# Context of batch 0 in four pieces, memsets behind the LayerNorm, L0 attention in units of 8 heads with MoE steps between

## The chip, the cores and the metric

The kernel runs on 1 core of one Trainium2 chip. The metric is the time of one execution on the device in microseconds (us), lower is better; the median of several runs is compared. Five engines work in parallel, each with its own in-order program: TensorE (PE in the profile; PEld is its weight load), VectorE (DVE), ScalarE (ACT), GpSimd (POOL) and SyncE (SP), which here issues all DMA transfers. They wait for each other through semaphores. SBUF is the working memory of 128 partitions; PSUM has 8 banks of 128 x 512 floats, and matmuls write only there.

## The reference, cut to what matters

The input x is 4 batches x 128 rows x 128 features, the context 4 x 2048 x 128. Two layers follow each other, everything in float32:

```python
x = x + L0_xattn(layernorm(x), ctx, ctx, Wq, Wk, Wv, mask)      # one head, 2048 keys, masked softmax
x = x + L0_attn(layernorm(x), kernel, WO)                       # 16 heads of 64, 128 keys
x = x + L0_ffn(layernorm(x), gate_w, gate_b, w1, b1, w2, b2)    # 8 experts, 2 picked for each row
x = x + L1_xattn(ctx, layernorm(x), Wq, Wk, Wv, lambdas)        # 32 half heads, differential
x = x + L1_attn(layernorm(x), ...)                              # linear attention and a feed-forward
x = x + L1_ffn(layernorm(x), ...)                               # 32 experts, 8 picked, 2 shared
```

For the stage that the change is about, with batch b, head h, s and t rows:

```python
q, k, v = (einsum('bsm,hmd->bhsd', x, kernel[i]) for i in range(3))
attn = softmax(einsum('bhsd,bhtd->bhst', q, k) * scale)         # 16 heads, 128 x 128 each
out = einsum('bhst,bhtd->bhsd', attn, v)                        # then all heads times WO
```

## The kernel before, in words

Each engine's program is written out by hand in its own block; the order in which instructions stand there is the order in which the engine runs them, and each wait holds back all that stands behind it on that engine.

**Front.** SP issues x, six raw weights (lines 504 to 507), the context of batch 0 as one load of 1 MB, the mask of batch 0, the contexts of batches 1 to 3 (line 524) and small loads. DVE makes the LayerNorm's statistics and the four xn steps (line 433) once POOL has the inverse root (line 478). POOL then fills two score buffers (`scores0`, line 644). PE multiplies and transposes the raw weights (lines 1325 to 1329), transposes xn (484), projects it (1333) and waits for DVE's copy into aux_t (838). Only then come the 16 context transposes of batch 0 (1344, in four groups, each copied by ACT at line 686) and the scores of batch 0 (1368). The masked copy (853) needs scores, mask and filled buffer. After that the batches of the cross attention run in a pipeline: transposes for batch b+1 beside the projections of batch b.

**L0 attention.** PE projects queries and keys for all batches in 8 pairs of heads (1416, 1420) over banks 0 to 3, ACT and DVE copy them out (732, 901). Then, for each of the four batches, the steps take all 16 heads at a time: scores into banks 0 to 3 (1429), maximum and its scaling on DVE (919, 922), 16 exps on ACT (754), reciprocal and normalising on DVE (926, 928), 16 transposes on PE in four groups (1537), four copies on ACT (736), 32 weighing matmuls (1555) into banks 4 and 6, copy on DVE (934), output projection (1452), addition to x (944). The values of all batches are projected ahead of the loop (1440, 1444, copies 941). The scores of batch b+1 wait for all exps of batch b, as they share banks. Only one batch is in flight between scores and weighing; x of batch b is added at the start of turn b+1.

**First MoE, batch 0.** Its steps stand between those of the attention: row norm (455 to 474, the inverse root on POOL, 469), gate logits (1468), gates (950 to 969), hidden layers in four parts (1479) with ReLUs (976), transposed gates (1488), eight experts (1504) with weighted additions on DVE (989, 994). Parts 0 to 2 of the hidden layers run in turns 2 and 3, the last and all experts behind the attention. Then come 8 warm-up matmuls (498), the next row norm (statistics at 455) and the queries of the L1 attention (1512), whose long loop (scores 1649, exps 774, weighing 1667) holds the batches 1 to 3 of the MoE between its steps.

**Also near.** POOL waits for the last value projection, then fills `spread_q` (662) and writes 12 pieces of it (666), and only then makes the row norms' roots (469). ACT waits for all stored key parts before the first exps, as the probabilities take their place. SP waits for the attention's scores before it loads `k_square` (line 581).

## Time and profile before

| | us |
|---|---|
| median of 3 runs (lowest, highest) | 564.13 (563.11, 565.72) |
| profiled execution, time | 568.12 |
| profiled execution, span | 566.3 |
| PE busy in the span | 487.4 (86%) |
| ACT busy | 347.1 (61%) |
| DVE busy | 202.5 (36%) |
| POOL busy | 53.2 (9%) |

All rows come from the profiled execution. Its times count from the span's start. A timeline row merges like instructions: start, length from first to last, engine, line, what is written and read, how many, and in brackets how long the engine had been idle and what released it. The granted clock (PEclk) is the share of PE's full clock in a stretch; its two levels are 1.2 and 2.4 GHz, 0.50 and 1.00.

### The profile page before, as it was taken

To read this page: it belongs to the slowest core of one execution; us is meant where nothing else is said; L and a number is where in the kernel's file an instruction comes from. 1 tells how busy PE (TensorE), PEld (TensorE's weight loads), DVE (VectorE), ACT (ScalarE), POOL (GpSimd) and SP (SyncE) were. 2 spreads that over 40 slices of the span, in tenths; PEclk is the share of its full clock that TensorE was granted. 3 is DMA by queue.
4 is the path that set the end of the run, shared out by engine and by line. 5 is a ranking of instruction groups with operands and counts; after the bars stand their busy time and mean duration, and the time that the engine had idled before them with its cause. 6 is when DMAs were issued, how large, how long until landed. Compare 5 with 4: busy or idle time off the path is not lost.

```text
span 566.3 us, 9115 instructions
## 1 busy us (share of the span) xinstructions
PE 487.4 (86%) x3713; PEld 248.4 (44%) x3713; DVE 202.5 (36%) x552; ACT 347.1 (61%) x546; POOL 53.2 (9%) x76
## 2 busy tenths in 40 slices
PE   5988987897766679999799998999989997668697
PEld 2566665543655643443144432444232222345336
DVE  4235325248554352214022240313314101644852
ACT  1356455225663019989799799988999994213420
POOL 4044244103000000000000000000000000000000
PEclk8699999999997879999799999999999999779989
DMA  7774494796000008050700407022199000000000
GB/s 233 185 187 136 163 350 170 260 237 135 2 1 0 2 2 176 1 113 16 153 2 10 104 16 154 1 65 48 34 213 141 2 1 5 1 1 1 0 1 19
DMA packets 35783, 47.26 MB, mean 83 GB/s; under 512 B 12188, under 2 KB 26264, under 8 KB 35096
## 3 DMA queue, kind: packets, MB, share of 16 engines
q1 hardware_dynamic: 35736, 46.62, 32.2%
q8 instruction: 31, 0.51, 0.4%
q14 instruction: 16, 0.13, 0.1%
HBM read 32.19 MB, written 14.42 MB: 82 GB/s over the span
## 4 chain that ended last, share of the span: by engine, by line
PE 56%; DVE 17%; ACT 13%; issue 6%; DMA 4%; SPq 1%; POOL 1%; POOLq 0%; DVEq 0%; ACTq 0%
PE ps L1667 14%; PE ps L1649 7%; ACT k_parts L774 6%; PE ps L1504 4%; PE ps L1479 4%; PE ps L1368 3%; PE ps L1385 3%; PE ps L1793 3%; DMA wide<-q_rep 2%; PE ps L1821 2%; ACT work L700 2%; DVE k_parts L928 2%; DVE x_res L994 2%; DVE max L858 2%; PE ps L1686 1%
## 5 line engine op out<-in xcount | busy, mean ns | idle before, releaser
L774 ACT ACTIVATE k_parts<-ps 128x1024 f32<-128x1024 f32 x256 | 240.4, 1090 | 22.6 <-PE ps L1649 22.5
L1667 PE MATMUL ps<-k_parts,v 128*32 128x512 f32 x1024 | 138.1, 612 | 4.3 <-DVE weights L1076 3.3
L1649 PE MATMUL ps<-wide,work 48*128 48x256 bf16 x1024 | 85.2, 274 | 9.9 <-DMA wide<-q_rep 5.1
L1649 PEld LDWEIGHTS ps<-wide,work 48*128 48x128 bf16 x1024 | 36.3, 94 | 82.8 <-ACT k_parts L774 62.2
L1667 PEld LDWEIGHTS ps<-k_parts,v 128*32 128x32 f32 x1024 | 20.2, 108 | 32.9 <-issue 24.4
L498 PE MATMUL ps<-ident_h 128*128 128x512 bf16 x114 | 29.4, 412 | 4.0 <-POOL ident_h L640 2.6
L976 DVE TENSOR_SCALAR wide<-ps,b_cols 128x128 f32<-128x128 f32 x64 | 18.0, 345 | 37.6 <-PE ps L1479 37.6
L1076 DVE COPY weights<-ps 128x512 f32<-128x512 f32 x8 | 5.5, 690 | 65.9 <-PE ps L1667 65.9
L469 POOL TENSOR_TENSOR rstd<-var_eps,minus_half 128x1 f32<-128x1 f32 x8 | 4.3, 543 | 253.2 <-DVE var_eps L459 253.2
L1479 PEld LDWEIGHTS ps<-xn_t,k_parts 128*128 128x128 f32 x128 | 17.2, 199 | 24.0 <-issue 13.6
L754 ACT ACTIVATE k_parts<-ps,nmax 128x128 f32<-128x128 f32 x64 | 22.4, 407 | 5.8 <-DVE nmax L922 5.8
L1479 PE MATMUL ps<-xn_t,k_parts 128*128 128x128 f32 x128 | 22.5, 306 | 3.1 <-DVE wide L976 2.4
L1504 PE MATMUL ps<-k_parts,wide 128*128 128x128 f32 x128 | 21.4, 314 | 3.4 <-DVE x_res L994 3.2
L1504 PEld LDWEIGHTS ps<-k_parts,wide 128*128 128x128 f32 x128 | 17.7, 212 | 14.8 <-issue 7.5
L1358 PEld LDWEIGHTS ps<-small_w,wide 128*128 128x128 f32 x128 | 16.3, 191 | 15.7 <-ACT v L693 12.4
L736 ACT COPY k_parts<-ps 128x512 f32<-128x512 f32 x16 | 8.9, 587 | 23.1 <-PE ps L1537 23.1
L1358 PE MATMUL ps<-small_w,wide 128*128 128x128 f32 x128 | 17.4, 279 | 6.3 <-ACT v L693 6.3
L489 ACT COPY xn_t<-ps 128x512 f32<-128x512 f32 x4 | 2.3, 585 | 31.3 <-PE ps L484 31.3
L498 PEld LDWEIGHTS ps<-ident_h 128*128 128x128 bf16 x114 | 11.8, 107 | 18.5 <-issue 6.1
L994 DVE SCALAR_TENSOR_TENSOR x_res<-ps,small_w,x_res 128x128 f32<-128x128 f32 x32 | 11.2, 351 | 23.6 <-PE ps L1504 22.4
L1793 PE MATMUL ps<-xn_t,k_parts 128*128 128x512 f32 (+1 forms) x36 | 18.7, 650 | 0.6 <-DVE work L1308 0.6
L650 POOL TENSOR_TENSOR k_parts<-weights,k_parts 128x512 bf16<-128x512 f32 x16 | 18.5, 1158 | 1.3
(247 smaller groups left out, 630.0 us busy)
## 6 DMA issues: line engine op xcount, KB each, us to landing
key_rep<-k_parts SPq DMA_DIRECT2D x24, 512.0 KB, 6.3
work<-key_rep SPq DMA_DIRECT2D x64, 192.0 KB, 5.5
work<-in_mask_BxS_ik SPq DMA_DIRECT2D x4, 1024.0 KB, 6.0
wide<-key_rep SPq DMA_DIRECT2D x1, 2048.0 KB, 12.8
q_rep<-weights SPq DMA_DIRECT2D x24, 64.0 KB, 2.0
wide<-q_rep SPq DMA_DIRECT2D x6, 192.0 KB, 3.8
k_parts<-in_L_ffn_w SPq DMA_DIRECT2D x1, 1024.0 KB, 5.6
k_parts<-in_L_ffn_W_gate_up SPq DMA_DIRECT2D x2, 512.0 KB, 7.3
```

Of the source, the lines that this page charges most:

```text
L498: nc.tensor.matmul(ps[:, bank, :].rearrange("p (a c) -> p a c", a=4), ident_h[:], ident_h[:].unsqueeze(1).to_broadcast([P, 4, P]), start=T ...
L650: nc.gpsimd.tensor_tensor(k_parts[:, 2, n * BANK:(n + 1) * BANK], k_left[:, n % 2, :], k_parts[:, 1, n * BANK:(n + 1) * BANK], ALU.subtract)\
L754: ex = nc.scalar.activation(probs1[b % 2][:, h, :], ps[:, h // 4, (h % 4) * S:(h % 4 + 1) * S], ACT.Exp, bias=nmax1[:, b, h:h + 1], scale= ...
L774: nc.scalar.activation(probs_d[:, at:at + 2 * BANK], ps[:, bank:bank + 2, :].rearrange("p k c -> p (k c)"), ACT.Exp, scale=SCALE1).then_in ...
L976: r = nc.vector.tensor_scalar(h0_t[:, i, :], ps[:, SIDE_BANK, (i % 4) * S:(i % 4 + 1) * S], b1_cols[:, i:i + 1], 0.0, ALU.add, ALU.max)
L994: nc.vector.scalar_tensor_tensor(x[:, b, :], ps[:, SIDE_BANK, at:at + D], gates0[:, b, e:e + 1], x[:, b, :], ALU.mult, ALU.add)\
L1358: mm = nc.tensor.matmul(ps[:, 3, c * P:(c + 1) * P], ctx_t[:, (4 * n + c) * P:(4 * n + c + 1) * P], wv1_t, start=True, stop=True)
L1479: mm = nc.tensor.matmul(ps[:, SIDE_BANK, (i % 4) * S:(i % 4 + 1) * S], w1_0[:, i // HC0, i % HC0, :], xn_t[:, b * S:(b + 1) * S], start=Tr ...
L1504: mm = nc.tensor.matmul(ps[:, SIDE_BANK, at:at + D], h0_t[:, HC0 * e + i, :], w2_0[:, e, i, :], start=(i == 0), stop=(i == HC0 - 1))
L1649: mm = nc.tensor.matmul(ps[:, 2 * (u % NBUF) + half, i * QW:(i + 1) * QW], key_ring[rows, g, c * P:(c + 1) * P], q_rows[b % 2][rows, g * Q ...
L1667: mm = nc.tensor.matmul(ps[32 * i:32 * (i + 1), SUM_BANK, :].rearrange("p (h c) -> p h c", h=2), v1[:, at_v:at_v + 32], probs[:, :, i % 2, :],
L1793: mm = nc.tensor.matmul(ps[0:rows, 2 + i + 3 * (m % 2), :], gate_up[:, i, m * P:m * P + rows], xn_t[:], start=True, stop=True)
```

## The change

The context of batch 0 is loaded by four transfers of a quarter each, with a semaphore each. Its first two groups of transposes stand before and behind the transposes of xn, the other two behind the projection. POOL fills the score buffers after the four xn steps. The raw weights' products go to banks 5 and 7.

The L0 attention works in units h of 8 heads (batch h // 2, half h % 2), each with two score banks. The order of PE, DVE and ACT is written out unit by unit: scores of later units ahead of the transposes and the weighing of earlier ones, value projections and their copies spread over the first five units, and all steps of the first MoE for batch 0 between the later units. Query and key projections use banks 4 to 7, and the scores of unit 0 come after four of the eight pairs. The constants on DVE move behind unit 6. After the experts 4 warm-ups remain of 8. Three pairs of semaphores become one pair.

```diff
-            for b in range(B):
+            for j in range(GB):
+                sp.dma_start(ctx_sb[:, 4 * j:4 * j + 4, :], ctx_d[0][:, 4 * j:4 * j + 4, :]).then_inc(ctx_piece[j], 16)
+            load_mask(0)
+            for b in range(1, B):
                 sp.dma_start(ctx_sb[:, b * KC:(b + 1) * KC, :], ctx_d[b]).then_inc(ctx_loaded[b], 16)
-                if b == 0:
-                    load_mask(0)
...
-            sp.wait_ge(s1_mm, B)
+            sp.wait_ge(s1_mm, 2 * B)
...
             norm_gpsimd(pool, 0)
+            pool.wait_ge(ln_xn, B)
             for b in range(2):
                 nc.gpsimd.memset(scores0[b], -99999.0).then_inc(s0_fill, 1)
...
-            for j in range(GB):
+            context_group(0)
+            norm_scalar(act, 0)
+            for j in range(1, GB):
                 context_group(j)
...
+            def exps_heads(h, quarters=(0, 1)):
+
+                b, k = h // 2, h % 2
+                act.wait_ge(s1_max, 2 * h + 2)
+                if h >= 4:
+                    act.wait_ge(p1_trans, 2 * (h - 3))
+                for s in [8 * k + 4 * quarter + j for quarter in quarters for j in range(4)]:
+                    ex = nc.scalar.activation(probs1[b % 2][:, s, :], ps[:, s // 4, (s % 4) * S:(s % 4 + 1) * S],
+                                              ACT.Exp, bias=nmax1[:, b, s:s + 1], scale=SCALE0,
+                                              accum_out=sum1[:, b, s:s + 1])
+                if 1 in quarters:
+                    ex.then_inc(s1_exp, 1)
...
+            for i in range(5):
+                queries0_out(i)
             act.wait_ge(k_stored, 16 * B * len(PAIRS_QK))
...
+            exps_heads(0, (0,))
+            queries0_out(5)
+            exps_heads(0, (1,))
+            queries0_out(6)
+            queries0_out(7)
+            for h in range(2 * B):
+                if h + 1 < 2 * B:
+                    exps_heads(h + 1)
+                if h == 5:
                     gate_exps(0)
...
+                probs1_out(h)
...
+            def max_heads(h):
+                b, half = h // 2, slice(8 * (h % 2), 8 * (h % 2) + 8)
+                dve.wait_ge(s1_mm, h + 1)
+                nc.vector.tensor_reduce(max1[:, b, half], ps[:, 2 * (h % 2):2 * (h % 2) + 2, :].rearrange("p k (h c) -> p (k h) c", c=S),
                                         AX.X, ALU.max).then_inc(s1_max, 1)
-                dve.wait_ge(s1_max, 2 * b + 1)
-                nc.vector.tensor_scalar_mul(nmax1[:, b, :], max1[:, b, :], -SCALE0).then_inc(s1_max, 1)
-
...
+            def normalise(h):
+                b, half = h // 2, slice(8 * (h % 2), 8 * (h % 2) + 8)
+                dve.wait_ge(s1_exp, h + 1)
+                nc.vector.reciprocal(rsum1[:, b, half], sum1[:, b, half]).then_inc(s1_norm, 1)
+                dve.wait_ge(s1_norm, 2 * h + 1)
+                nc.vector.tensor_tensor(probs1[b % 2][:, half, :], probs1[b % 2][:, half, :],
+                                        rsum1[:, b, half].unsqueeze(2).to_broadcast([P, HEADS // 2, S]), ALU.mult)\
                   .then_inc(s1_norm, 1)
...
-            def heads_out(b):
-                dve.wait_ge(h1_mm, b + 1)
-                nc.vector.tensor_copy(heads_t.rearrange("p (k i) c -> p k (i c)", k=2), ps[:, 4:8:2, :])\
-                  .then_inc(h1_ready, 1)
-
-            max_heads(0)
-            for b in range(B):
-                for i in range(2):
-                    dve.wait_ge(v0_mm, 2 * b + i + 1)
-                    nc.vector.tensor_copy(v0[:, b, BANK * i:BANK * (i + 1)], ps[:, 4 + i, :]).then_inc(v0_ready, 1)
+            def heads_out(h):
+                dve.wait_ge(h1_mm, h + 1)
+                nc.vector.tensor_copy(heads_t[:, 4 * (h % 2):4 * (h % 2) + 4, :],
+                                      ps[:, 6, :].rearrange("p (i c) -> p i c", c=S)).then_inc(h1_ready, 1)
+
+            def values0_out(m):
+                bank = 6 + m % 2 if m < 4 else 7
+                dve.wait_ge(v0_mm, m + 1)
+                nc.vector.tensor_copy(v0[:, m // 2, BANK * (m % 2):BANK * (m % 2 + 1)], ps[:, bank, :]).then_inc(v0_ready, 1)
...
+            for i in range(4):
+                keys0_out(i)
+            max_heads(0)
+            for i in range(4, PAIRS):
+                keys0_out(i)
+            normalise(0)
+            max_heads(1)
+            values0_out(0)
+            values0_out(1)
+            max_heads(2)
+            normalise(1)
+            values0_out(2)
+            values0_out(3)
+
+            max_heads(3)
+            heads_out(0)
+            values0_out(4)
+            normalise(2)
+            values0_out(5)
+
+            max_heads(4)
+            heads_out(1)
+            values0_out(6)
+            normalise(3)
+            values0_out(7)
+            add_heads(0)
+            row_norm_stats(dve, 0, 0)
+
+            max_heads(5)
+            row_norm_vector(dve, 0, 0)
+            heads_out(2)
+            normalise(4)
+            row_norm_out(dve, 0, 0, SIDE_BANK)
+
+            max_heads(6)
+            scores_of_gates(0)
+            heads_out(3)
+            normalise(5)
+            relus(0, 0)
+            add_heads(1)
+
+            max_heads(7)
+            heads_out(4)
+            relus(0, 1)
+            normalise(6)
+            scale_gates(0)
+            relus(0, 2)
+
+            heads_out(5)
+            relus(0, 3)
+            normalise(7)
+            gates_out(0)
+            add_heads(2)
+            add_experts(0, 0)
+
+            heads_out(6)
+            constants()
+            add_experts(0, 1)
+            heads_out(7)
+            add_experts(0, 2)
             add_heads(B - 1)
-            relus(0, 3)
-            gates_out(0)
-            add_experts(0, 0)
-            add_experts(0, 1)
-            add_experts(0, 2)
             row_norm_stats(dve, 0, 1)
...
             def transpose_group(n):
-                if n % GB == 0:
+                if n < GB:
+                    pe.wait_ge(ctx_piece[n], 16)
+                elif n % GB == 0:
                     pe.wait_ge(ctx_loaded[n // GB], 16)
...
+            transpose_group(0)
+            norm_tensor(pe, 0)
+            transpose_group(1)
+            pe.wait_ge(front_ready, 2)
+            pe.wait_ge(ln_done, 1)
+            nc.tensor.matmul(ps[:, 4, :], wqk0, xn_t[:], start=True, stop=True).then_inc(front_mm, 1)
+            for n in range(2, GB):
+                transpose_group(n)
             pe.wait_ge(qk_ready, 1)
             for b in range(B + 1):
                 for j in range(GB):
-                    if b < B:
+                    if 1 <= b < B:
                         transpose_group(GB * b + j)
                     if b >= 1:
...
+            def scores_heads(h):
+
+                b, k = h // 2, h % 2
+                if b == 0:
+                    pe.wait_ge(q0_ready, 4 * (k + 1))
+                    pe.wait_ge(k0_ready, 4 * (k + 1))
+                else:
+                    pe.wait_ge(s1_exp, h - 1)
+                for i in range(4 * k, 4 * k + 4):
                     for odd in range(2):
                         rows = slice(DH * odd, DH * (odd + 1))
-                        mm = nc.tensor.matmul(ps[:, 2 * odd + i // 4, (i % 4) * S:(i % 4 + 1) * S],
+                        mm = nc.tensor.matmul(ps[:, 2 * k + odd, (i % 4) * S:(i % 4 + 1) * S],
                                               q0_t[rows, i, b * S:(b + 1) * S], k0_t[rows, i, b * S:(b + 1) * S],
                                               start=True, stop=True)
                 mm.then_inc(s1_mm, 1)
...
+            def transpose_heads(h):
+
+                b, k = h // 2, h % 2
+                pe.wait_ge(s1_norm, 2 * h + 2)
+                for i in range(2):
+                    if h >= 1:
+                        pe.wait_ge(p1_ready, 2 * (h - 1) + i + 1)
+                    for c in range(4):
+                        tr = nc.tensor.transpose(ps[:, 4 + i, c * S:(c + 1) * S],
+                                                 probs1[b % 2][:, 8 * k + 4 * i + c, :], ident[:])
+                    tr.then_inc(p1_trans, 1)
...
+            def weigh_heads(h):
+
+                b, k = h // 2, h % 2
+                pe.wait_ge(p1_ready, 2 * h + 2)
+                pe.wait_ge(v0_ready, min(2 * B, max(4, h + 1)))
+                if h >= 1:
+                    pe.wait_ge(h1_ready, h)
+                if h >= 2 and h % 2 == 0:
+                    pe.wait_ge(x_done, B + h // 2)
...
+            def values0(m):
+
+                bank = 6 + m % 2 if m < 4 else 7
+                if m >= 2:
+                    pe.wait_ge(v0_ready, m - 1 if m < 4 else m)
+                nc.tensor.matmul(ps[:, bank, :], xn_t[:, m // 2 * S:(m // 2 + 1) * S],
+                                 w_qkv[:, 2, BANK * (m % 2):BANK * (m % 2 + 1)], start=True, stop=True).then_inc(v0_mm, 1)
...
+            for i in range(4):
+                project0(i)
+            scores_heads(0)
+            for i in range(4, PAIRS):
+                project0(i)
+            scores_heads(1)
+            values0(0)
+            transpose_heads(0)
+            values0(1)
+            scores_heads(2)
+            values0(2)
+            values0(3)
+
+            scores_heads(3)
+            weigh_heads(0)
+            values0(4)
+            transpose_heads(1)
+            values0(5)
+
+            scores_heads(4)
+            weigh_heads(1)
+            values0(6)
+            transpose_heads(2)
+            values0(7)
+            project_heads(0)
+
+            scores_heads(5)
+            weigh_heads(2)
+            transpose_heads(3)
+            pe.wait_ge(v0_ready, 2 * B)
+            norm_row(0, 0)
+
+            scores_heads(6)
+            gate_logits(0)
+            weigh_heads(3)
+            transpose_heads(4)
+            hidden(0, 0)
+            project_heads(1)
+
+            scores_heads(7)
+            weigh_heads(4)
+            hidden(0, 1)
+            transpose_heads(5)
+            hidden(0, 2)
+
+            weigh_heads(5)
+            hidden(0, 3)
+            transpose_heads(6)
+            turn_gates(0)
+            project_heads(2)
+            for e in range(3):
+                expert(0, e)
+
+            weigh_heads(6)
+            transpose_heads(7)
+            for e in range(3, 7):
+                expert(0, e)
+            weigh_heads(7)
+            expert(0, 7)
             project_heads(B - 1)
-            hidden(0, 3)
-            turn_gates(0)
-            for e in range(E0):
-                expert(0, e)
-            keep_warm(8, 0)
+            keep_warm(4, 0)
             norm_row(0, 1)
```

## Rows read from the trace of the kernel before

**Rows 1.** windows: stretch, us, busy us (x) of PE, PEld, DVE, ACT, POOL; PEclk, DMA

```profile
12.00:20.00 8.00, 6.54 (x20) 3.84 (x19) 0.69 (x1) 2.34 (x4) 0.00 (x0) 0.50 1.05 302
109.47:124.35 14.88, 13.97 (x32) 6.03 (x33) 5.68 (x10) 4.68 (x8) 0.00 (x0) 1.00 0.89 268
124.35:175.00 50.65, 36.86 (x355) 28.06 (x355) 30.95 (x54) 29.29 (x142) 5.67 (x14) 1.00 0.24 52
...
194.00:204.00 10.00, 6.79 (x26) 5.18 (x26) 3.79 (x13) 0.00 (x0) 0.43 (x1) 0.50 0.00 1
```

**Rows 2.** timeline, the front and two later instances: start us, us, engine, line

```profile
4.30 0.87 SPq L524 DMA_DIRECT2D wide<-in_ctx  x1
...
5.92 3.69 POOL L644 MEMSET work<- 128x2048 f32 x2
6.00 3.76 DVE L433 TENSOR_SCALAR xn<-x_res,mean_var,rstd 128x128 f32<-128x128 f32 x4 [1.15 <-POOL rstd L478]
...
7.01 10.22 SPq L524 DMA_DIRECT2D wide<-in_ctx  x3
...
13.28 0.69 DVE L838 COPY aux_t<-ps 128x512 f32<-128x512 f32 x1 [3.52 <-PE ps L1333]
...
14.03 3.76 PE L1344 MATMUL ps<-ident,wide 128*128 128x128 f32 x16 [0.78 <-DVE aux_t L838]
...
18.46 5.98 PE L1368 MATMUL ps<-wide,aux_t 128*128 128x512 f32 x8 [0.68 <-ACT wide L686]
...
24.28 0.60 PE L1344 MATMUL ps<-ident,wide 128*128 128x128 f32 x4
...
36.80 3.67 PE L1368 MATMUL ps<-wide,aux_t 128*128 128x512 f32 x8 [0.26 <-ACT work L708]
...
107.24 1.11 DVE L433 TENSOR_SCALAR xn<-x_res,mean_var,rstd 128x128 f32<-128x128 f32 x4 [1.13 <-POOL rstd L478]
```

**Rows 3.** DMA issues of 0 to 5 us: xcount, KB each, us to landing

```profile
x_res<-in_x SPq DMA_DIRECT2D x1, 256.0 KB, 2.7
...
wide<-in_ctx SPq DMA_DIRECT2D x1, 0.5 KB, 6.7
```

**Rows 4.** context loads issued in 6.5 to 8.2 us: time to landing

```profile
DMA to landing us min/median/max: 10.4/11.7/12.9
```

**Rows 5.** the six loads of raw weights, line 507: issues, and time to landing

```profile
L507 SPq DMA_DIRECT2D k_parts<-in_L_xattn_Wq x2: 432/460/489, 1.2 to 3.6; - x2
...
DMA to landing us min/median/max: 2.1/2.2/2.4
```

**Rows 6.** lines of 109 to 205 us: xcount | busy us, mean ns | idle before

```profile
L928 DVE TENSOR_TENSOR k_parts<-k_parts,rsum 128x2048 f32<-128x2048 f32 x4 | 9.2, 2291 | 0.1
L919 DVE TENSOR_REDUCE max<-ps 128x16 f32<-128x2048 f32 x4 | 9.1, 2285 | 1.1 <-PE ps L1429 1.1
L736 ACT COPY k_parts<-ps 128x512 f32<-128x512 f32 x16 | 8.9, 587 | 23.1 <-PE ps L1537 23.1
...
L1429 PE MATMUL ps<-wide 64*128 64x128 f32 x128 | 8.2, 278 | 2.0 <-DVE wide L901 0.9 <-DVE wide L941 0.8 <-ACT k_parts L754 0.4
...
L1452 PE MATMUL ps<-weights,wide 128*128 128x128 f32 x64 | 8.0, 278 | 4.3 <-DVE wide L934 4.3
```

**Rows 7.** timeline around the attention and its end

```profile
113.80 0.39 SPq L558 DMA_DIRECT2D k_parts<-in_L_ffn_w  x1
...
135.46 2.66 POOL L662 MEMSET weights<- 128x3072 bf16 x1 [28.25 <-PE ps L1444]
...
138.18 2.46 POOL L666 COPY weights<-ident_h 128x64 bf16<-128x64 bf16 x12
...
148.37 0.55 POOL L469 TENSOR_TENSOR rstd<-var_eps,minus_half 128x1 f32<-128x1 f32 x1 [7.72 <-DVE var_eps L459]
...
202.79 0.29 DVE L455 BATCH_NORM_STATS2 stats<-x_res 128x6 f32<-128x128 f32 x1
```

**Rows 8.** window of line 754 alone, the 16 exps of batch 2

```profile
153.82:159.51 5.69, 5.69 (x32) 1.00 0.00 1
```

More of the change, by code:

```diff
@@ L255, in build_program @@
         ctx_loaded = [sem(f"ctx_loaded{b}") for b in range(B)]
+        ctx_piece = [ctx_loaded[0]] + [sem(f"ctx_piece{j}") for j in range(1, GB)]
         mask_loaded = sem("mask_loaded")
@@ L1410, in _, with project0 @@
             pe.wait_ge(qkv0_loaded, 16)
-            pe.wait_ge(cols_ready, 1)
+            pe.wait_ge(front_ready, 3)
             pe.wait_ge(ln_done, 2)
-            for i in range(PAIRS):
+            def project0(i):
                 if i >= 2:
                     pe.wait_ge(q0_ready, i - 1)
-                nc.tensor.matmul(ps[:, i % 2, :], w_qkv[:, 0, 2 * DH * i:2 * DH * (i + 1)], xn_t[:],
+                nc.tensor.matmul(ps[:, 4 + i % 2, :], w_qkv[:, 0, 2 * DH * i:2 * DH * (i + 1)], xn_t[:],
                                  start=True, stop=True).then_inc(q0_mm, 1)
@@ L1446, in _ @@
-            pe.wait_ge(v0_ready, 2 * B)
+            def transpose_heads(h):
+                b, k = h // 2, h % 2
+                pe.wait_ge(s1_norm, 2 * h + 2)
+                for i in range(2):
+                    if h >= 1:
[4 more added lines that the diff above has]
+                    tr.then_inc(p1_trans, 1)
@@ new lines, in weigh_heads @@
+            def weigh_heads(h):
[6 more added lines that the diff above has]
+                    pe.wait_ge(x_done, B + h // 2)
+                for i in range(4 * k, 4 * k + 4):
+                    for odd in range(2):
+                        at = (8 * k + 4 * odd + i % 4) * S
+                        head = 2 * i + odd
+                        mm = nc.tensor.matmul(ps[DH * odd:DH * (odd + 1), 6, (i % 4) * S:(i % 4 + 1) * S],
+                                              v0[:, b, head * DH:(head + 1) * DH], probs1_t[b % 2][:, at:at + S],
+                                              start=True, stop=True)
+                mm.then_inc(h1_mm, 1)
```

184 lines of the change are left out of this document (40 added, 144 removed).

## The prediction

> **What bounds the kernel now.** I read the windows by stage first, since the change touches two stages: the front up to the scores of batch 0 (about 24 us), and the L0 attention with the first MoE behind it, from its first projection at 109.5 to the row statistics of batch 0 at 202.8, 93.3 us. PE is neither idle nor full there: 13.97 of 14.88 us in the projections, but 36.86 of 50.65 after them, and from 194 to 204 the granted clock is at the lower of its two levels, 0.50 [rows 1]. So no engine bounds this stage; a round trip does. Scores, maximum, exps, normalise, transposes, copies and weighing of one batch follow each other, and while ACT or DVE works on all 16 heads PE waits. In the front the timeline shows a chain: xn on DVE, transposes, projection, copy of aux_t, and only then the transposes of the context at 14.03, released by aux_t [rows 2]. From 12 to 20 PE runs at 0.50 too [rows 1]. What comes behind each stage (cross attention, the long L1 attention, the tail) isn't edited; it starts earlier by what the stage before it gains.
>
> **The front, part by part.** *Memsets.* The two fills of scores0 run on POOL from 5.92 for 3.69 us, and the four xn steps beside them take 3.76 us; the same four steps take 1.11 us where POOL is quiet [rows 2]. With the fills put behind xn they end at 6.00 + 1.11 = 7.1 instead of 9.76. The fills then run 7.1 to 10.9; the first masked copy needs half of the scores of batch 0, which will not be there before 15, so they cost nothing.
>
> *Four pieces.* SP issues the context of batch 0 at 4.30 and it lands 6.7 us later, at 11.0; the load of x, as large as one piece, lands 2.7 us after issue [rows 3]. A first piece then lands at 7.0 to 8.2 and the last at about 11 as before, because the bytes are the same. I take 8.2. PE: four transposes cost 0.6 us at the full clock [rows 2], so 8.2 to 8.9; xn's transposes to 9.6, ACT's copy to 10.3, the second group beside it; the wqk0 projection to 11.4 and DVE's copy of aux_t (0.7) to 12.1, with groups 2 and 3 beside them to 12.7, their copies to 13.3. The scores of batch 0 then start at 13.3, not 18.46, and take 3.67 us where the clock was full instead of 5.98 [rows 2]: end 17.0, before 24.4. The next thing PE needs is the context of batch 1. Its load was issued at 7.01 and landed 10.4 us later [rows 4], at 17.4. Three more issues now stand ahead of it on SP, 0.46 us each by the small loads [rows 5], so 17.4 to 18.8; with the DMA engines full in that stretch (1.05 [rows 1]) I take 18.0. The mask's load keeps its place ahead of that one, so it isn't the last. PE's first transposes for batch 1 began at 24.28 [rows 2]. **Front: 24.3 - 18.0 = 6.3 us**; the bounds are 3.4 (PE stays at the lower clock: wqk0 2.0, eight transposes 1.9, scores 5.98, end 20.9) and 6.9 (the context at 17.4).
>
> *Against it:* pieces could each pay x's 2.7 us one after another: the last at 4.30 + 10.8 = 15.1, scores 16.3 to 20.0, gain 4.3. The Trainium skill speaks for that (DMA: Bandwidth & Descriptors, sections "Anatomy of one DMA" and "Measured"): a fixed cost of about 2 us for each transfer, and the advice to batch to 1 MiB. By the trace such transfers overlap: six weights of 64 KB, issued within 1.2 to 3.6 us, each landed 2.1 to 2.4 us after its own issue [rows 5].
>
> **The attention.** Prices from the lines of this stage [rows 6], each halved for 8 heads: scores 8.2 / 8 = 1.03 on PE, maximum 9.1 / 8 = 1.14 plus 0.2 for its scaling, normalise 9.2 / 8 = 1.15 plus 0.25 for the reciprocal (estimates, under the 0.29 of a 128x128 step [rows 7]; these two small ones now run twice as often, 4 x 0.45 = 1.8 us more on DVE), weighing, as many matmuls as the scores, 1.0, two copies on ACT 8.9 / 8 = 1.1, output projection 2.0 a batch. A value copy is as large as that of aux_t, 0.69, and four ReLUs as large as four xn steps, 1.1 [rows 2]. Other 128x128 matmuls on PE by L1452's 0.125 each and a release: 8 transposes 1.1, hidden 1.15, three experts with bias 1.75, four 2.0. Exps: 16 heads 5.69 [rows 8], so 8 take 2.9. A value projection takes 0.9 (0.86 is the pitch that 32 matmul pieces, two a projection, in 13.97 us give [rows 1]).
>
> *Work after the projections:* PE 7 scores 7.2, 8 values 7.2, 8 transposes 8.8, 8 weighings 8.0, 4 projections 8.2, 4 hidden 4.6, experts 4.3, small ones 0.9: 49.2 us. DVE: 7 maxima 9.4, 8 normalises 11.2, 16 copies 11.0, four ReLUs 4.4, and about 10 for the MoE's other steps, additions and constants: 46. ACT: 7 x 2.9 + 8 x 1.1 = 29. So PE could be the bound now, at 49.
>
> *The chain in the new order,* each step after the last wait of its engine, times as before without the front's gain:
> - Projections, cut by two scores: 109.5 to 126.15. Before, scores began at 124.35. PE waits about 0.8 us twice for the last key copy. ACT's wait for the stored keys comes after five copies, at 120; it ended by 113.80, when the load behind it was issued [rows 7]: nothing.
> - DVE, back to back (normalise 0, maximum 1, two value copies, maximum 2, normalise 1, two copies): 9.25, to 135.4; the weighing of unit 0 waits for that last copy, as it shares its bank.
> - PE back to back (weigh 0, transposes 1, scores 4, weigh 1, transposes 2, values 4 to 7): 8.95, to 144.35.
> - POOL waits for the last value matmul and then fills and writes spread_q: 2.66 + 2.46. The row norm of batch 0 stands behind it on POOL (0.55 more): 5.85, to 150.2. Before, the filling began at 135.46 and POOL then sat idle for 7.7 us until the row norm [rows 7]; here the norm's wait for POOL makes it 1.4 us late.
> - DVE row norm, heads 2, normalise 4, copy: 2.85, to 153.05.
> - PE gate logits, weigh 3, transposes 4, hidden 0: 3.6; projection of batch 1, scores 7, weigh 4: 4.1; hidden 1 and its ReLUs 2.35; DVE normalise 6, gate scaling, ReLUs 3.2: to 166.3.
> - PE hidden 3, transposes 6, gates, projection of batch 2, experts 0 to 2: 6.45; weigh 6, transposes 7, experts 3 to 6, weigh 7: 5.1; DVE's sums, heads 7, the last projection and its addition 3.7: to 181.6.
>
> The statistics follow at 181.6, before at 202.79 [rows 7]. **Attention: 21.2 us less.** The bounds: 27 if only PE's 49.2 counts (126.15 + 49.2 = 175.4), nothing or a loss if the order stalls (below). The constants on DVE (1.3 us) move into a wait for PE; four warm-ups fewer stand beside the row norm; without that cover they could only save. SP's wait for 8 score units ends at 160 in place of 161, and the load behind it isn't due for 50 us. Semaphore merges and bank numbers cost nothing: the instructions stay.
>
> **Sum.** 6.3 + 21.2 = 27.5, less 0.5 for hand-offs not listed: 27. Against the profiled execution's 568.12 that is 541; it stood 4.0 above the median of 564.13, so the median goes to **537**.
>
> **The rivals.**
> - *The round trip is hidden only in part* (0.17). DVE has 46 us of work in 55, in a fixed order with the MoE steps between, and ACT takes the exps of unit h+1 ahead of the copies of h, so a late maximum delays transposed copies twice. For it: in the list DVE releases PE several times. Against: no wait of PE in it exceeds 1.5 us. Half the gain: 564.1 - 6.3 - 10.6 = 547.
> - *The front gains little* (0.12): pieces one after another, or the lower clock: 3.4 to 4.3, so 539 to 540.
> - *Slower: PE falls to the lower clock through the whole attention* (0.05). Place: 126 to 181, many short bursts between waits. In 194 to 204 the clock was 0.50 with PE busy 6.79 of 10 us [rows 1]. PE's 49.2 us would be 98, the end 126.15 + 98 = 224, so 21.7 us later: 564.1 - 6.3 + 21.7 = 579. It decides from the point where PE's work passes 76.6 us (202.8 - 126.15), a mean clock of 0.64. Against: PE is busy 49 of 55 us, more than in 124 to 175, where 36.86 of 50.65 kept 1.00 [rows 1].
> - *It doesn't do what it says* (0.02): the units run one after another because each next unit's scores wait for the exps of the one before in the same banks, gains and extra fixed costs cancelling: about 562.
>
> **How the numbers follow.** The forecast, 537, holds 0.64. The range runs from 531 (6.9 and 26.5) to 548 (the first rival); what is left out is the slow rival, no change, and little else. A measurement of this kernel can tell about 0.5%, 2.8 us. Faster by more: 0.64 + 0.17 + 0.12, 0.93; within: 0.02; slower: 0.05.
>
> **What would show it.** xn's four steps at about 1.1 us; scores of batch 0 begin at 13 to 14; batch 1's first transposes at 18, released by the DMA. Row statistics of batch 0 at 175 (181.6 - 6.3); POOL's row norm right behind its spread copies, DVE waiting for it; granted clock 1.00 from 120 to 176 and PE busy near 90% there. Wrong: PE idle for over 2 us at a time in that stretch with DVE as releaser; a clock of 0.50 in it; or a later stage that doesn't move by the same amount.

## The result and the profile after

The changed kernel took **540.62 us** (539.05 to 542.97, 4 runs) beside 564.92 of the kernel before on the same chip: ratio 0.9566, 95% interval 0.9506 to 0.9626. Run again later, on another chip, it took 537.72 us (536.54 to 539.94, 6 runs) beside 565.17: 0.9545 (0.9493 to 0.9596). The first profiled execution took 542.97, with a span of 540.9; that of the second, called the rerun below, has a span of 535.5. A run over 1.5% above the fastest of its kernel counts as slow, and is left out below where single runs are compared.

The marks of the change in the timeline of the first profile, one row for each:

```profile
5.93 1.12 DVE L431 TENSOR_SCALAR xn<-x_res,mean_var,rstd 128x128 f32<-128x128 f32 x4 [1.15 <-POOL rstd L476]
...
7.11 3.55 POOL L644 MEMSET work<- 128x2048 f32 x2 [1.21 <-DVE xn L431]
...
7.73 0.74 PE L1391 MATMUL ps<-ident,wide 128*128 128x128 f32 x4
...
12.64 3.67 PE L1415 MATMUL ps<-wide,aux_t 128*128 128x512 f32 x8 [0.82 <-ACT wide L685]
...
18.01 0.66 PE L1391 MATMUL ps<-ident,wide 128*128 128x128 f32 x4 [1.70 <-DMA wide<-in_ctx]
...
104.57 1.10 PE L1472 MATMUL ps<-xn_t,weights 128*128 128x512 f32 x2 [0.77 <-ACT xn_t L487]
...
178.53 0.28 DVE L453 BATCH_NORM_STATS2 stats<-x_res 128x6 f32<-128x128 f32 x1
```

Against [rows 2]: the xn steps are down from 3.76 to 1.12 us, the scores of batch 0 start at 12.64 and not 18.46, and take 3.67 instead of 5.98, and batch 1 starts at 18.01 instead of 24.28. PE waits 1.70 us there for the context of batch 1. The row statistics that end the attention stage come at 178.53 instead of 202.79 [rows 7].

The windows of that stage alone, from the first L0 projection to those statistics (columns as in [rows 1]), in the profile of before, the first of after, and the rerun:

```profile
109.47:202.79 93.32, 69.32 (x504) 49.95 (x505) 47.49 (x90) 36.41 (x155) 5.67 (x14) 0.91 0.27 71
```

```profile
104.57:178.53 73.96, 67.24 (x504) 49.05 (x505) 49.65 (x111) 36.14 (x155) 5.34 (x14) 0.95 0.33 82
```

```profile
102.82:173.66 70.84, 64.12 (x504) 46.11 (x505) 49.36 (x110) 36.04 (x155) 5.34 (x14) 1.00 0.36 93
```

PE runs 504 matmuls in all three. What is not PE busy was 93.32 - 69.32 = 24.0 us and is 6.7 in both profiles of after: 17.3 us of PE's idle time are gone. The rest is the granted clock: 0.91 over the stage before, 0.95 and 1.00 after, and with it PE's busy time falls from 69.32 to 67.24 and 64.12. DVE's work grew by 2 us and lies beside PE. The profile of before is an execution at a low clock: with the same attention, the kernel of the first experiment below ran this stage in 90.46 us at 0.98, with 24.5 us of PE not busy. So the idle time is the kernel's, and about 2.9 us of the difference to before (93.32 - 90.46) are the clock of one execution.

The whole span of the rerun is 30.8 us shorter than before (566.3 - 535.5): 6.65 up to the first projection, 22.48 in the stage, 1.7 behind it. In the first profile it is 25.4: 4.90, 19.36 and 1.1. The two profiles of one kernel differ by 5.4 us, and they do so in a few places only. One is in the stage itself; here its timeline, first profile:

```profile
140.08 2.66 POOL L662 MEMSET weights<- 128x3072 bf16 x1 [37.82 <-PE ps L1530]
142.81 2.17 POOL L666 COPY weights<-ident_h 128x64 bf16<-128x64 bf16 x12
144.94 0.55 POOL L467 TENSOR_TENSOR rstd<-var_eps,minus_half 128x1 f32<-128x1 f32 x1
...
145.52 0.35 DVE L462 TENSOR_SCALAR xn<-x_res,mean_var,rstd 128x128 f32<-128x128 f32 x1 [1.05 <-POOL rstd L467]
...
146.02 0.30 PE L1549 MATMUL ps<-ident,xn 128*128 128x128 f32 x1 [1.07 <-DVE xn L462]
...
148.10 0.59 PE L1554 MATMUL ps<-gate_w,xn_t 128*128 128x8 f32 x2 [0.69 <-DVE xn_t L472]
148.62 1.98 PE L1520 MATMUL ps<-k_parts,wide 128*64 128x128 f32 x16
150.53 1.97 PE L1503 MATMUL ps<-ident,k_parts 128*128 128x128 f32 x8
```

and the same rows in the rerun:

```profile
143.19 0.55 POOL L467 TENSOR_TENSOR rstd<-var_eps,minus_half 128x1 f32<-128x1 f32 x1
...
144.27 0.30 PE L1549 MATMUL ps<-ident,xn 128*128 128x128 f32 x1 [1.07 <-DVE xn L462]
...
146.34 0.39 PE L1554 MATMUL ps<-gate_w,xn_t 128*128 128x8 f32 x2 [0.68 <-DVE xn_t L472]
146.66 1.09 PE L1520 MATMUL ps<-k_parts,wide 128*64 128x128 f32 x16
147.69 1.09 PE L1503 MATMUL ps<-ident,k_parts 128*128 128x128 f32 x8
```

The waits are the same to 0.01 us: PE idles 1.07 us for the row norm, whose root stands in POOL's queue behind the fill and the copies of `spread_q`, and 0.69 for the gate logits. In the first profile the granted clock then falls (0.52 over 148 to 155 us), and the weighing and the transposes behind it take 1.98 and 1.97 us; in the rerun it stays at 1.00, and they take 1.09 each. The same happens at 90 us, in the cross attention that nobody edited. First profile, then rerun:

```profile
90.00 2.07 PE L1405 MATMUL ps<-small_w,wide 128*128 128x128 f32 x8 [2.36 <-ACT v L692]
91.87 2.63 PE L1424 MATMUL ps<-ident,work 128*128 128x128 f32 x16
```

```profile
89.48 1.16 PE L1405 MATMUL ps<-small_w,wide 128*128 128x128 f32 x8 [2.36 <-ACT v L692]
90.48 1.91 PE L1424 MATMUL ps<-ident,work 128*128 128x128 f32 x16
```

### The profile page after: what moved, and what is told of

Read it like the earlier page. It is cut to its first block, busy times and chain, and to the rows that moved or that the text cites. A ratio compares the mean times of both kernels' runs of the same rounds, so it can differ in the third digit from the quotient of the medians.

```text
span 540.9 us, 9146 instructions
## 1 busy us (share of the span) xinstructions
PE 481.2 (89%) x3709; PEld 246.7 (46%) x3709; DVE 202.2 (37%) x572; ACT 347.2 (64%) x546; POOL 52.8 (10%) x76
## 4 chain that ended last, share of the span: by engine, by line
PE 58%; DVE 14%; ACT 12%; issue 6%; DMA 6%; SPq 3%; POOL 2%; POOLq 0%; DVEq 0%; ACTq 0%
PE ps L1770 15%; PE ps L1752 8%; ACT k_parts L789 6%; PE ps L1565 4%; PE ps L1896 3%; PE ps L1590 3%; PE ps L1432 3%; DMA wide<-q_rep 2%; PE ps L1415 2%; DMA wide<-in_ctx 2%; PE ps L1924 2%; DVE max L873 2%; ACT work L699 2%; PE ps L1789 2%; DVE x_res L1012 1%
## 5 line engine op out<-in xcount | busy, mean ns | idle before, releaser
L496 PE MATMUL ps<-ident_h 128*128 128x512 bf16 x110 | 27.7, 404 | 4.3 <-POOL ident_h L639 2.6
L1565 PE MATMUL ps<-xn_t,k_parts 128*128 128x128 f32 x128 | 22.5, 306 | 1.1 <-DVE wide L994 1.1
L1590 PEld LDWEIGHTS ps<-k_parts,wide 128*128 128x128 f32 x128 | 15.6, 191 | 11.8 <-issue 7.5
L1590 PE MATMUL ps<-k_parts,wide 128*128 128x128 f32 x128 | 19.0, 289 | 0.8 <-DVE x_res L1012 0.6
L496 PEld LDWEIGHTS ps<-ident_h 128*128 128x128 bf16 x110 | 11.0, 104 | 17.9 <-issue 5.6
L476 POOL TENSOR_TENSOR rstd<-var_eps,minus_half 128x4 f32<-128x4 f32 x6 | 6.1, 1023 | 127.8 <-DVE var_eps L428 91.8
```

Source lines behind the costliest of these rows:

```text
L496: nc.tensor.matmul(ps[:, bank, :].rearrange("p (a c) -> p a c", a=4), ident_h[:], ident_h[:].unsqueeze(1).to_broadcast([P, 4, P]), start=T ...
L1565: mm = nc.tensor.matmul(ps[:, SIDE_BANK, (i % 4) * S:(i % 4 + 1) * S], w1_0[:, i // HC0, i % HC0, :], xn_t[:, b * S:(b + 1) * S], start=Tr ...
L1590: mm = nc.tensor.matmul(ps[:, SIDE_BANK, at:at + D], h0_t[:, HC0 * e + i, :], w2_0[:, e, i, :], start=(i == 0), stop=(i == HC0 - 1))
```

## The experiments

Diffs are against the kernel after, unless they say before. The first four ran on one chip (565.55 us for before there), the next four on another (565.39), the last three on a third (565.17).

**One part alone: the front.** The kernel before with the four pieces, the moved fills and the front's new order; the attention stays in its old form.

> The front's part of the change alone (four pieces, fills behind xn, raw products in banks 5 and 7, the new order of the first transposes), the attention as before. Theory (the front is worth what stands between batch 1's first transposes at 24.28 and the landing of its context, 18.0): 6.3 us less at that point, so 558 beside 564.5, and the start of the L0 projections at 103.3 to 104.6 in place of 109.5. Rival (the gain of the front is given back in the cross attention, whose rhythm is set by later loads): below 2 us, 563 or more.

558.16 us (557.88 to 559.92), ratio 0.9869 (0.9827 to 0.9911): 7.4 us less. Batch 1's first transposes start at 17.50, the first projection at 104.01, and its stage, with the old attention:

```profile
104.01:194.47 90.46, 65.96 (x505) 46.99 (x506) 47.49 (x90) 36.31 (x155) 5.67 (x14) 0.98 0.26 66
```

By the marks the front is worth 6.8 us at batch 1's first transposes (24.28 - 17.50) and 5.5 at the first projection (109.47 - 104.01), near what was forecast for it; the 7.4 us of the medians can't be told from that. The pieces, the moved fills and the new order came together here; no run has the new order with a single load.

**One part alone: the attention.** The kernel after with the front of before.

> The attention's part alone (units of 8 heads, MoE steps between, constants behind), the front as before. Theory (stage from first projection to row statistics 74 us in place of 93.3): 19 us less, 545, and together with the front alone the two savings add up to the whole change's 24 within 1.5 us. Rival (the parts need each other, as the clock or a load carries over from one to the other): the savings do not add up by over 3 us.

544.69 us (543.67 to 546.04), ratio 0.9618 (0.9578 to 0.9657): 20.9 us less. Its stage, with the clock at 1.00:

```profile
109.63:180.47 70.84, 64.13 (x504) 46.11 (x505) 49.37 (x110) 36.03 (x155) 5.34 (x14) 1.00 0.35 92
```

The two savings add up to 28.3; the whole change saved 24.3 on its first chip and 27.5 with the rerun, so the sum holds to within 1 us in one and misses by 4 in the other. By times alone neither the theory nor the rival is decided. By the profiles, which lie in stages that follow each other, the two add up: 5.5 us at the first projection in one (4.9 and 6.7 with the whole change), and the very stage of the rerun, 70.84 us, in the other.

**Units without the MoE between them.** On PE, DVE and ACT all steps of the first MoE for batch 0 go behind the last unit:

```diff
-            norm_row(0, 0)
...
-            gate_logits(0)
...
-            hidden(0, 0)
...
             project_heads(B - 1)
+            norm_row(0, 0)
+            gate_logits(0)
+            for k in range(4):
+                hidden(0, k)
+            turn_gates(0)
+            for e in range(E0):
+                expert(0, e)
             keep_warm(4, 0)
```

> The changed kernel with the units of 8 heads, but all steps of the first MoE for batch 0 behind the attention instead of between its units. Theory (both the units and the cover of the MoE by them pay): PE loses about 10 us of work from the attention and gets a serial chain of about 21 us behind it, so 11 us slower than the changed kernel, 551 to 553; that splits the attention's 19 into some 8 for the units and 11 for the cover. Rival A (the units pay alone, the MoE's place is indifferent): within 3 us of 540.6. Rival B (only the cover pays): 559 or more.

557.49 us (556.24 to 559.61), ratio 0.9858 (0.9812 to 0.9905): that lies between the theory (551 to 553) and rival B (559 or more), and leaves next to nothing beside the front alone (558.16). Windows of the units, up to the last addition to x, and of the MoE behind them:

```profile
102.76:164.29 61.53, 54.98 (x432) 37.66 (x432) 39.72 (x69) 35.39 (x152) 4.84 (x13) 1.00 0.42 106
164.29:193.23 28.94, 17.92 (x73) 15.08 (x74) 10.58 (x42) 0.49 (x3) 0.55 (x1) 0.59 0.00 1
```

Two of the rows of PE in the second window:

```profile
167.57 2.04 PE L1564 MATMUL ps<-xn_t,k_parts 128*128 128x128 f32 x8 [0.42 <-DVE small_w L967]
170.83 2.08 PE L1564 MATMUL ps<-xn_t,k_parts 128*128 128x128 f32 x8 [1.22 <-DVE wide L993]
```

The units alone take 61.5 us, PE busy for 55.0 of them. By itself the MoE takes 28.9: PE waits for each group of four ReLUs (1.22 us), and the clock falls to 0.50, so that eight hidden matmuls take 2.04 to 2.08 us for the 1.06 of the rerun. Put between the units the same MoE adds 70.84 - 61.53 = 9.3 us to the stage of the rerun, no more than PE's busy time grows by (64.12 - 54.98 = 9.1). So 19.6 us of the stage hang on the filling, a part of it through the clock: the MoE's matmuls keep PE busy for 17.9 us behind the units and add 9.1 between them. Both windows together take 90.47 us, as long as the old attention in the run with the front alone (90.46), where part of the MoE stood between the batches and PE idled 24.5 us: units with the MoE behind them, where the clock fell, bring no gain over the old order. That units of 8 heads are needed to make the places is argued and not shown, as no run puts more of the MoE between steps of 16 heads.

**The fills back.** `pool.wait_ge(ln_xn, B)` is left out, so the fills run beside xn again.

> The changed kernel with the two fills of the score buffers right behind the root again, beside the xn steps. Theory (with the pieces in place the front waits for the context of batch 1 at 18.0, so xn 2.6 us later is hidden): xn's four steps take 3.7 us again, the scores of batch 0 start 1.5 to 2.6 us later, batch 1's first transposes still begin at 18.0 to 18.5, and the time is within 0.7 us of the changed kernel's 540.6. Rival (the fills are what the front's gain comes from): 2.5 us or more slower, 543 or more.

542.75 us (537.88 to 545.72), ratio 0.9607 (0.9561 to 0.9653). In the profile xn takes 4.12 us, and the scores of batch 0 start 1.4 us later:

```profile
14.05 3.67 PE L1414 MATMUL ps<-wide,aux_t 128*128 128x512 f32 x8 [0.82 <-ACT wide L684]
...
17.84 0.66 PE L1390 MATMUL ps<-ident,wide 128*128 128x128 f32 x4
```

Batch 1's transposes still start at 17.84, straight behind the scores: the delay takes the place of the 1.7 us for which PE waited in the profile of the change. Of moving the fills no gain shows at these marks. The median lies 2.1 us above the 540.62 of the change, between the theory (within 0.7) and the rival (2.5 or more), and settles nothing, as its own runs spread by 8 us, along with their mean granted clock (537.88 at 0.980, 545.72 at 0.962).

**POOL's queue, in two versions.** First the root of the row norm ahead of the fill of `spread_q`:

```diff
+            row_norm_gpsimd(pool, 0, 0)
             pool.wait_ge(v0_mm, 2 * B)
             nc.gpsimd.memset(spread_q, 0.0).then_inc(fill0, 1)
...
             for b in range(B):
-                row_norm_gpsimd(pool, b, 0)
+                if b >= 1:
+                    row_norm_gpsimd(pool, b, 0)
```

> GpSimd takes the root of the first row norm ahead of the fill and the copies of spread_q, nothing else changes. Theory (the root waits only behind those in GpSimd's queue): the root, which ended at 145.5 us in the profile of the changed kernel, ends near 142, the row norm follows it at about 142.5 to 144, the final row statistics come 1.4 us earlier or more, and the time falls to about 539. Rival (the fill that then runs beside the VectorE's part of the row norm holds it, as the memsets held the x step in front: 3.76 us where it takes 1.12 alone): the root is early, the VectorE's step is two us longer or late, the row norm ends near 145.5 as before, and the time stays within 1 us of the changed kernel's.

542.03 us (540.14 to 546.92), ratio 0.9605 (0.9547 to 0.9663). POOL and DVE in its timeline:

```profile
143.69 0.55 POOL L467 TENSOR_TENSOR rstd<-var_eps,minus_half 128x1 f32<-128x1 f32 x1 [40.67 <-DVE var_eps L457]
144.19 2.66 POOL L663 MEMSET weights<- 128x3072 bf16 x1
...
145.03 1.90 DVE L462 TENSOR_SCALAR xn<-x_res,mean_var,rstd 128x128 f32<-128x128 f32 x1
```

The rival's mechanism held. The root no longer waits, but DVE's step on 128x128 elements takes 1.90 us where it takes 0.35, and ends at 146.93, just behind the end of the fill at 146.85. That is 41.6 us behind the first projection (105.32), in the change 41.3. It is the front's pattern again [rows 2]. The Trainium skill (SBUF — State Buffer, section "SBUF: two separate sides") says that GpSimd and some of VectorE's operations share a pair of ports, which one of them holds for a whole instruction while the other stands still; this row agrees in that the step ends behind the fill, though only by 0.08 us, less than the 0.35 of the step alone. In this profile too the clock falls, behind a wait of PE of 1.39 us: 0.55 over 148 to 155, the weighing takes 1.98 us, and the stage 74.14.

The second version also holds the fill until the row norm is written:

```diff
+            row_norm_gpsimd(pool, 0, 0)
+            pool.wait_ge(row_xn, 1)
             pool.wait_ge(v0_mm, 2 * B)
```

> As the run before, and GpSimd also waits until the VectorE has written the row norm before it begins to fill spread_q. Theory (queue order costs 1.4 us, and the pause that it opens on TensorE is what the clock's fall to 0.50 at 148 to 155 us follows): row norm done near 144, TensorE idle under 0.5 us there, the clock stays at 1.00 behind it, the stage from the first L0 projection to the final row statistics takes 70.5 to 71.5 us where the changed kernel's profile had 74.0, and the time is 537 to 538. Rival (the clock falls there whatever the pause): only the 1.4 us come, 539.5. Spread_q is needed only at 183 us, so its delay costs nothing in either.

536.43 us (535.16 to 538.18), ratio 0.9513 (0.9461 to 0.9565), on the same chip as the version above, and the narrowest spread there. Its rows:

```profile
142.37 0.34 DVE L462 TENSOR_SCALAR xn<-x_res,mean_var,rstd 128x128 f32<-128x128 f32 x1
...
142.78 2.66 POOL L664 MEMSET weights<- 128x3072 bf16 x1 [1.20 <-DVE xn L462]
...
142.87 0.29 PE L1552 MATMUL ps<-ident,xn 128*128 128x128 f32 x1
...
144.94 0.39 PE L1557 MATMUL ps<-gate_w,xn_t 128*128 128x8 f32 x2 [0.68 <-DVE xn_t L472]
145.26 1.09 PE L1523 MATMUL ps<-k_parts,wide 128*64 128x128 f32 x16
```

The first pause is gone, the clock stays at 1.00, and the stage takes 69.66 us (102.66 to 172.32). Against the 70.84 of the rerun, where the clock stayed too, the queue's order was worth 1.2 us. Stage and time are both a little better than expected, but whether the pause makes the clock fall is not decided by this, as the rerun kept it behind the same pause.

**The pause filled.** POOL's order as in the change; PE runs five matmuls of the identity (`keep_warm(5, 7)`) ahead of `norm_row(0, 0)`.

> GpSimd's queue stays as in the changed kernel, but TensorE runs five matmuls of the identity (about 0.25 us each at full clock, into a bank that is free) while it waits for the row norm at 145 us. If the clock's fall behind the pause is what the stage lost beyond the queue's 1.4 us: the row norm still comes at 145.5, the clock stays at 1.00 from 146 to 156, the weigh, transpose and hidden matmuls there take 1.1 us instead of 1.9, and the time falls by 2 to 3 us to about 538. If the pause has no part in the clock: the same stage time within 0.5 us, 540.5 to 541.

542.98 us (537.57 to 546.14), ratio 0.9598 (0.953 to 0.9665). The row norm's transpose runs at 144.00 behind the five, the weighing and the transposes after it take 1.09 us each, and the stage takes 70.85. So in the stage it came out as the theory wanted, and yet the time, expected near 538, did not fall: in its profile the stretch behind the stage, which is not edited, took 369.1 us, in the rerun 361.8. With the rerun beside it, which has the same 70.84 without any filling, this run can't tell whether the filling held the clock; the theory is neither shown nor refuted.

**Batch 1 in pieces.** Its context, too, comes in four transfers, each group of PE behind its own:

```diff
-            for b in range(1, B):
+            for j in range(GB):
+                sp.dma_start(ctx_sb[:, KC + 4 * j:KC + 4 * j + 4, :], ctx_d[1][:, 4 * j:4 * j + 4, :]).then_inc(next_piece[j], 16)
+            for b in range(2, B):
...
+                elif n < 2 * GB:
+                    pe.wait_ge(next_piece[n - GB], 16)
```

> The context of batch 1 comes in four pieces too, with a wait of TensorE ahead of each group of it. Theory (its single transfer is what batch 1's first transposes wait for, until 18.0 us): they start when the PE is through with batch 0, near 16.4, its groups follow the pieces without a pause over 0.5 us, and the front is 1.5 us shorter: 539. Rival (the bytes bind: in front of 18 us the transfers run as fast as they can, so pieces only share the same end): the first group of batch 1 starts at 16.4 and the fourth still waits until about 18 to 19.5, with the first L0 projection less than 0.5 us earlier: 540.3 to 541.

539.1 us (536.88 to 543.69), ratio 0.9573 (0.9511 to 0.9636). Two starts of groups of batch 1, and the first projection:

```profile
15.60 0.60 PE L1396 MATMUL ps<-ident,wide 128*128 128x128 f32 x4
...
17.79 0.60 PE L1396 MATMUL ps<-ident,wide 128*128 128x128 f32 x4
...
102.09 1.10 PE L1477 MATMUL ps<-xn_t,weights 128*128 128x512 f32 x2 [0.77 <-ACT xn_t L488]
```

Batch 1 starts 2.4 us earlier than in the first profile of after and 1.9 earlier than in the rerun, and PE does not wait between its groups: the wait for the whole transfer held it there, not the last bytes. At the first projection 0.7 us of that are left beside the rerun (102.82), with a fall of the clock at 90 us in this profile that the rerun doesn't have. The rival fell in the front; in the time the gain is inside the spread. In the attention stage the clock fell here as well (0.55 over 146 to 148, 0.88 over 148 to 155), behind the same pauses, and the stage took 72.45 us.

**The whole change again, and two sums of what gained.** Three kernels on one chip: the unchanged kernel, the second version of POOL's queue with batch 1 in pieces, and that with five warm matmuls in the pause at 87 to 90 us.

> The changed kernel itself, unchanged, to stand beside the two versions below on one chip. Both theories: 540 to 542 us. If single runs of it spread by 4 us or more, the theory that the spread is the granted clock wants the runs in the order of their mean granted clock, 0.960 to 0.980, at 0.7 to 1 us for each us of time not granted; the rival (the spread has another source, a transfer for example) wants no such order.

> Both edits that gained when made alone: the root of the row norm ahead of spread_q with the fill held until the row norm is written, and the context of batch 1 in four pieces. Theory (the two lie in different stages, so they add): first L0 projection near 100.5 to 102, stage from there to the final row statistics 69.7 without a fall of the clock, 534 to 535.5 us, which is 1.5 to 2 below the root alone (536.4) and 5 to 6 below the changed kernel. Rival (what the front gains only shifts the work against the clock and is lost in other stretches at 0.50): 536 to 538, no better than the root alone.

> As the run before, and five matmuls of the identity on TensorE in the pause of the cross attention at 87 to 90 us (the wait for the last values, 2.4 us in the trace of before and after alike). Theory (the clock's fall at 88 to 96 us, seen in the profiles of the changed kernel and of three of its variants, follows that pause): no fall there, the matmuls of values and transposes behind it at 1.16 and 1.91 us, and up to 1.7 us less than the run before where that one falls, the same where it does not. Rival (matmuls of the identity push the fall to a later pause, as in the warm gap at 145 us): the same time within 1 us.

```
                    median   runs                ratio    95% interval
unchanged           537.72   536.54 to 539.94    0.9545   0.9493 to 0.9596
root and pieces     536.73   533.53 to 541.55    0.9503   0.9445 to 0.9561
and warm matmuls    538.03   535.28 to 541.41    0.9557   0.9499 to 0.9615
```

The unchanged kernel came out below the 540 to 542 expected. In the profile of root and pieces, the parts add: first projection at 101.41, row statistics at 171.07, a stage of 69.66. That is 2.6 us ahead of the rerun (173.66). Its span is 1.5 us longer all the same (537.0). Windows from the row statistics to the end, a stretch that none of these kernels edits; rerun, then root and pieces:

```profile
173.66:535.50 361.84, 327.34 (x2710) 135.89 (x2708) 113.84 (x388) 263.44 (x301) 7.90 (x11) 0.97 0.24 50
```

```profile
171.07:537.00 365.93, 331.88 (x2710) 138.04 (x2708) 113.92 (x388) 263.42 (x301) 7.90 (x11) 0.95 0.24 49
```

The same 2710 matmuls take 4.1 us longer at the lower clock. In the profiles of all variants this stretch took from 360.7 us at 0.98 (the fill held) to 369.1 at 0.95 (the pause filled). Single runs on this chip with their mean granted clock:

```
before            559.67 at 0.975   565.17 at 0.960   567.44 at 0.957
unchanged         536.54 at 0.983   537.63 to 539.94 at 0.977 (five runs)
root and pieces   533.53 at 0.983   535.88 at 0.977   536.50 at 0.978   536.96 at 0.971   539.08 at 0.968
```

From 533.53 to 539.08 the time grows by 5.6 us and the time not granted (us x (1 - clock)) from 9.1 to 17.3, so by 0.68 us for each; in before, 7.8 for 10.4, 0.75. On this chip and the second the spread between runs of one kernel goes largely with the clock. It is not the whole: five runs of the unchanged kernel at 0.977 spread by 2.3 us, and the four of the attention alone have no such order (543.67 at 0.968, 546.04 at 0.972). The rival for root and pieces held on the median: no measurable gain over the change. At the same mean clock of 0.977 it took 535.88 to the others' 537.63 at best, one run only. The warm matmuls brought nothing that shows, and could not: neither the profile with them nor the two without had a fall at 88 to 96.

## Why the prediction was right, and where not

- **Front, 6.3 us:** 6.27 in the first profile (24.28 to 18.01), 6.8 in that of the front by itself. The steps were those named: pieces overlap (the last groups of batch 0 at 11.05 in the rerun), the scores at the full clock, then the single load of batch 1 as the end. The price for pieces one after another, with its 4.3 us, is out. What the prediction cites for it from the Trainium skill (DMA: Bandwidth & Descriptors, sections "Anatomy of one DMA" and "Measured") was measured there on transfers issued by GpSimd; here SP issues them, and the last piece's transposes began 6.9 us after the first issue (4.13 to 11.05), where the single load took 6.7 [rows 3]. The fills were rightly seen as free, but their move shows no gain either: with the fills back batch 1 started at 17.84.
- **Attention, 21.2 us:** 19.4 in the first profile, 22.5 in the rerun, 20.9 by itself in time. Against the 90.46 us of the old attention at a clock of 0.98 it is 19.6 in the rerun; the rest of the 22.5 is the low clock of the profile that the forecast started from. The halved prices were a little low (maximum 1.22 for 1.14, normalise 1.22 for 1.15) and the small ones a little high (0.18 and 0.20 for 0.20 and 0.25). The chain gave a stage of 72.1 us; at the full clock it is 70.84, and it came in the order that was written: the weighing of unit 0 starts 26.3 us behind the first projection in the rerun (forecast 25.9), the root ends at 40.9 (40.7). DVE's stretch of 9.25 us in it is partly luck: the prices listed there add up to 8.24, and the 9.3 of the rerun hold 1.2 us of waits for PE, which the prediction took as none ("back to back"). The statistics, forecast for 175, came at 178.53 and 173.66.
- **The root behind POOL's copies, 1.4 us late:** shown, 1.2 us. Taking the root ahead does not mend it by itself, since the fill then runs beside DVE's step.
- **Clock 1.00 from 120 to 176:** this step missed. In the first profile it was 0.83 over 140 to 160, with 0.52 from 148 to 155. The 3.1 us that separate the two stages are that fall. Of the profiles with the MoE between the units, six have the first pause as it was (1.07 us) or longer, and three of them fall behind it (the first profile, the root ahead, batch 1 in pieces) while three keep 1.00 (the rerun, the old front, the fills back); all four in which the pause is gone or filled keep it. That speaks for a part of the pause in it, but ten profiles are too few to show it. PE's busy share, 89.6% in the first profile (50.16 of 56), was as forecast.
- **Later stages move by the same amount:** not in every run. The first profile gave 1.2 us back around 90 us (from batch 1's first transposes to the first projection 86.56 us, in the rerun 85.32), to a fall of the clock that the rerun doesn't have.
- **The rivals:** round trip partly hidden (547) fell with PE's idle time, 24.0 to 6.7 us. The lower clock through the whole attention (579) did not come; it came for 7 us in the first profile. In the MoE put behind it came for most of the stretch (0.59), where the gain went. Units that run one after another (562) did not come either.
- **The sum, 537:** both medians, 540.62 and 537.72, lie above it, the second by less than a run differs from the next. The step from the profiled execution to the median took the 4.0 us between them as if they lay outside of what the change saves; by the profile of the front alone some 2.9 of them lay in the attention stage, in what was saved. By that one profile the sum would have been 540. What stays open is what decides, in the same kernel behind the same pauses, whether the clock falls: filling a pause by matmuls moved no median.

## What to carry to other kernels

Splitting a serial chain into half units pays when another phase's work is put into the holes: here units with the MoE behind them gave nothing over the old order, and the MoE between them 19.6 us. When GpSimd has a long fill to do, look for a VectorE step beside it that TensorE waits for, and hold the fill until that step is through; moving the waiting instruction ahead in the queue wasn't enough here. Judge an edit of 1 to 3 us by the timeline's marks at equal clock, not by a median whose runs differ by 8 us.

## What the runs showed of the hardware

- The same kernel with the same waits (1.07 and 0.69 us, PE else busy) ran the next 16 weighing matmuls in 1.98 us in one execution and in 1.09 in another: a fall of the granted clock to 0.50 isn't fixed by the program's order.
- A run's time goes largely, not wholly, with its mean granted clock: on the third chip, from the fastest to the slowest run compared, 0.68 us (root and pieces) and 0.75 us (before) for each us not granted. The same 2710 matmuls behind the attention took 361.84 us at 0.97 in one profile and 365.93 at 0.95 in another.
- A DVE step of 0.35 us took 1.90 beside a fill of 2.66 us on POOL, and ended 0.08 us after it.
